# Gate and up products of two chunks moved into the attention's last stages, with those stages reordered

## The chip, the cores and the metric

The kernel runs on one core of a Trainium2 chip. The metric is the time of one execution on the device, in microseconds (us); several executions are timed, and their median is compared. One more execution is recorded by the hardware profiler.

## What is computed

A decoder layer on two batches of 512 tokens with 1024 features: `x` gets the result of a state-space mixer, then of a quantized product with a context, then of a quantized feed-forward. The last two matter here:

```
def layer_end(x, ctx, s1, z1, s2, z2, w_gate, w_up, w_down):     # after the mixer
    q1 = fake_quant(layernorm(x), s1, z1)                        # 8-bit codes with a fixed scale
    q2 = fake_quant(ctx, s2, z2)
    x = x + q1 @ q2                                              # per batch: 512 x 1024 by 1024 x 1024
    n = quant_rows(layernorm(x))                                 # scale per row: max|.| / 127
    gate = n @ quant_rows(w_gate).T                              # 2752 outputs
    up = n @ quant_rows(w_up).T
    h = quant_rows(silu(gate) * up)
    return x + h @ quant_rows(w_down).T
```

## The kernel before, in words

The program has three parts, one after the other, each a block of five instruction streams (TensorE, VectorE, ScalarE, GpSimd and the sync engine, which issues transfers). Streams wait for each other on semaphores, and a barrier stands between the parts. The order of work on each engine is written out by hand.

`attend` takes the 1024 tokens as 8 tiles of 128. Each tile passes four stages. A adds the mixer's result to `x` and takes row statistics. For tiles 5 to 7 the mixer's result comes straight from a projection on TensorE into the banks `bank_o`. B makes the first code: VectorE normalises, ScalarE scales (`affine`), VectorE clips and rounds, TensorE transposes it (`turn_code`), ScalarE copies that (`copy_codeT`), TensorE sums its rows and multiplies it by the context (`cross`). C adds the cross product to `x` and takes statistics again. D makes the second code: VectorE normalises and finds each row's largest value, ScalarE scales (`affine3_of`), VectorE rounds, TensorE transposes it and spreads the row scales (`turn_code3`), and ScalarE keeps both (`keep_codes`) for the feed-forward. GpSimd takes the square roots.

The table `STAGES` has a row per step of the loop; each row says which tile is in A, B, C and D. Every engine walks through the same table and does its share of the row, in an order of its own within a row: VectorE does the first step of B, then A, the rest of B, D up to the scale, C, and the last step of D. Before, the last rows are, as (A, B, C, D): (6,5,4,3), (-,6,5,4), (7,-,6,5), (-,7,-,6), (-,-,7,-), (-,-,-,7). The projection for tile 7 runs on TensorE beside rows 6 and 7 (`BESIDE`). The three first chunks of gate and up weights are brought to `wT` by six transposing transfers of the sync queue, which stand behind the store of tile 6 and go out when the last projection no longer needs that memory.

`feed_forward` cuts the 2752 gate and up outputs into 22 chunks of 128 (the last has 64). For each chunk and batch (a slot, 44 in all) TensorE makes 8 gate and 8 up products of 128x512 into two banks. VectorE scales both, ScalarE applies silu, GpSimd multiplies, ScalarE and VectorE keep the largest values. Beside that, VectorE and ScalarE quantize `w_down` in 8 pieces, loaded by ScalarE's queue (L2028) and transposed by the sync queue (L1912), in portions tied to the slots. The weights of chunk c+3 are transferred (`load_wT`, L1905) when chunk c's products are through. Behind the last slot come the scales of `h` and the product with `w_down`.

## Time and profile before

| | |
|---|---|
| median of 3 runs | 1603.15 us (1601.87 to 1603.41) |
| profiled execution, its own time | 1614.99 us |
| its span, first to last instruction | 1613.2 us |
| TensorE matmul busy | 1379.2 us (85%) |
| VectorE busy | 1317.2 us (82%) |
| ScalarE busy | 936.2 us (58%) |
| GpSimd busy | 930.9 us (58%) |
| mean granted TensorE clock | 0.952 |

The table gives totals over the whole span. Where the engines differ from stage to stage, the stretches further down say more. PE is TensorE (PEld its weight loads), DVE VectorE, ACT ScalarE, POOL GpSimd, SP the sync engine; a q behind a name is that engine's queue of issues. Lines (L1949) are those of the kernel before. A granted clock of 1.00 is 2.4 GHz, 0.50 is 1.2 GHz. Buffer numbers are left out of the names: `code` is the first or the second code, `xn` either normalised tile, and `wout` is a large buffer of which `wT` is a part. The attention ends, and the feed-forward begins, at about 1345.6 us.

### The profile page before, as it was taken

To read this page: it belongs to the slowest core of one execution; us is meant where nothing else is said; L and a number is where in the kernel's file an instruction comes from. 1 tells how busy PE (TensorE), PEld (TensorE's weight loads), DVE (VectorE), ACT (ScalarE), POOL (GpSimd) and SP (SyncE) were. 2 spreads that over 40 slices of the span, in tenths; PEclk is the share of its full clock that TensorE was granted. 3 is DMA by queue.
4 is the path that set the end of the run, shared out by engine and by line. 5 is a ranking of instruction groups with operands and counts; after the bars stand their busy time and mean duration, and the time that the engine had idled before them with its cause. 6 is when DMAs were issued, how large, how long until landed. Compare 5 with 4: busy or idle time off the path is not lost. (4 is left out here: it accounts for less than half of the span.)

```text
span 1613.2 us, 17993 instructions
## 1 busy us (share of the span) xinstructions
PE 1379.2 (85%) x5576; PEld 719.2 (45%) x5576; DVE 1317.2 (82%) x1640; ACT 936.2 (58%) x1377; POOL 930.9 (58%) x767
## 2 busy tenths in 40 slices
PE   6998677788888877898899898898989967997798
PEld 3443244444444444464464454454434433443443
DVE  6585899999999988999899999999348655766684
ACT  1212467768868855878678878765432223665660
POOL 0000497988988968899989999998101002332200
PEclk9999799999999997989999999999999988998899
DMA  7598243443443432436887574664672123699404
GB/s 284 178 357 300 71 144 111 149 150 112 174 125 137 178 102 98 151 118 208 293 290 246 184 255 171 208 213 182 241 274 84 47 66 117 155 156 188 90 14 168
DMA packets 158796, 273.82 MB, mean 170 GB/s; under 512 B 76944, under 2 KB 94480, under 8 KB 153136
## 3 DMA queue, kind: packets, MB, share of 16 engines
q1 hardware_dynamic: 153232, 241.52, 46.2%
q10 hardware_dynamic: 5472, 31.20, 5.8%
q8 instruction: 43, 0.70, 0.2%
q14 instruction: 49, 0.40, 0.1%
HBM read 216.51 MB, written 39.12 MB: 158 GB/s over the span
## 5 line engine op out<-in xcount | busy, mean ns | idle before, releaser
L1253 DVE TENSOR_TENSOR_SCAN states<-decay,states 128x512 f32<-128x512 f32 x500 | 597.9, 1216 | 17.3 <-ACT decay L900 16.9
L900 ACT ACTIVATE decay<-delta,chan_sb 128x512 f32<-128x512 f32 x500 | 344.0, 690 | 225.0 <-DVE states L1253 222.7
L697 PE MATMUL turn<-ident,states 128*128 128x128 f32 x2048 | 325.4, 287 | 141.0 <-DVE states L1253 123.9
L697 PEld LDWEIGHTS turn<-ident,states 128*128 128x128 f32 x2048 | 253.4, 146 | 401.4 <-DVE states L1253 194.8
L1267 DVE SCALAR_TENSOR_TENSOR acc<-turn,pn,acc 128x512 f32<-128x512 f32 x360 | 264.8, 735 | 31.5 <-PE turn L697 30.1
L1086 POOL TENSOR_TENSOR states<-wout,sx 128x512 f32<-128x512 f32 x172 | 213.6, 1278 | 15.0 <-DVE wout L1240 15.0
L1086 POOL TENSOR_TENSOR states<-du,sx 128x512 f32<-128x512 f32 x172 | 213.4, 1275 | 0.1
L1107 POOL TENSOR_TENSOR acc<-acc,part 128x512 f32<-128x512 f32 x120 | 153.4, 1278 | 26.1 <-ACT part L910 26.1
L1949 PE MATMUL bank<-codes,wout 128*128 128x512 bf16 (+1 forms) x704 | 156.4, 386 | 10.2 <-DMA wout<-wq_scratch 9.2
L679 PE MATMUL bank_g<-wout,codes 128*128 128x512 f32 x256 | 132.6, 604 | 0.0
L605 PE MATMUL bank_u<-wout 128*128 128x512 f32 x224 | 113.5, 622 | 6.1 <-DVE wout L1185 3.5
L1949 PEld LDWEIGHTS bank<-codes,wout 128*128 128x128 bf16 (+1 forms) x704 | 70.0, 100 | 96.4 <-DMA wout<-wq_scratch 9.7
L1086 POOL TENSOR_TENSOR states<-du,b_more 128x512 f32<-128x512 f32 x84 | 104.5, 1278 | 0.0
L1086 POOL TENSOR_TENSOR states<-wout,b_more 128x512 f32<-128x512 f32 x84 | 104.4, 1283 | 0.0
L605 PE MATMUL bank_s<-wout 128*128 128x512 f32 x208 | 102.3, 605 | 0.2 <-DVE wout L1185 0.2
L679 PE MATMUL bank_s<-wout,codes 128*128 128x512 f32 x192 | 98.3, 594 | 0.0
L1671 POOL TENSOR_TENSOR rstd<-rstd,mhalf 128x1 f32<-128x1 f32 x16 | 13.4, 838 | 147.0 <-DVE rstd L1703 147.0
L910 ACT ACTIVATE part<-turn,pn 128x512 f32<-128x512 f32 x120 | 80.8, 673 | 16.3 <-PE turn L697 16.3
L1130 POOL TENSOR_TENSOR rs<-rs,mhalf 128x12 f32<-128x12 f32 x2 | 4.5, 2273 | 143.9 <-DVE rs L1216 143.9
L2071 POOL TENSOR_TENSOR hid<-gs,wout 128x512 f32<-128x512 f32 (+1 forms) x29 | 36.9, 1273 | 83.1 <-DVE wout L2107 81.2
L1114 POOL TENSOR_TENSOR y_out<-y_out,gbuf 128x512 f32<-128x512 f32 x32 | 40.7, 1271 | 60.0 <-ACT y_out L925 58.4
L840 ACT ACTIVATE wout<-wout,rnd,row_scales 128x512 f32<-128x512 f32 (+1 forms) x88 | 70.7, 804 | 0.0
(233 smaller groups left out, 2136.0 us busy)
## 6 DMA issues: line engine op xcount, KB each, us to landing
wout<-in_woutT SPq DMA_DIRECT2D x64, 512.0 KB, 5.0
sx<-bt_scratch SPq DMA_DIRECT2D x86, 256.0 KB, 3.7
codes<-in_wg SPq DMA_DIRECT2D x8, 2048.0 KB, 9.9
ubuf<-u_scratch SPq DMA_DIRECT2D x16, 1024.0 KB, 7.1
wout<-in_w_gate SPq DMA_DIRECT2D x26, 512.0 KB, 4.9
wout<-in_w_up SPq DMA_DIRECT2D x26, 512.0 KB, 4.9
raw_d<-in_w_down ACTq DMA_DIRECT2D x8, 1376.0 KB, 7.3
b_more<-bt_scratch SPq DMA_DIRECT2D x42, 256.0 KB, 3.7
```

Source lines behind the costliest of these rows:

```text
L605: last = pe.matmul(u_bank(i)[:, :], w_ring[:, i % 2, k * P:k * P + P], xT[:, k, b * L:b * L + L], start=(k == 0), stop=(k == KC - 1))
L679: mm = pe.matmul(gate_bank(G, j)[:, :], wg_buf[:, k, j * P:j * P + P], xT[:, k, b * L:b * L + L], start=(k == 0), stop=(k == KC - 1))
L697: last = pe.transpose(turn[t % 2][:, j * P:j * P + P], hbuf[:, s % 4, j, t * P:t * P + P], ident[:, :])
L840: act.activation(v, v, ACT.Identity, bias=rnd[0:n, 0:1], scale=keep.iw[0:n, u % 2, c:c + 1])\
L900: act.activation(decay_place(q), delta[:, G % 2, j, :], ACT.Exp, scale=a_col(GD * (G % GROUPS) + j, n)).then_inc(dA_done, 1)
L910: act.activation(part[:, k % 2, :], turn[ZT % 2][:, :], ACT.Copy, scale=pn[:, G // GROUPS, ZT, c:c + 1]).then_inc(part_done, 1)
L1086: pool.tensor_tensor(hbuf[:, s % 4, j, :], du[G % 2][:, j, :], b_row[s % 3], ALU.mult).then_inc(dbu_done, 1)
L1107: pool.tensor_tensor(a, a, part[:, k % 2, :], ALU.add).then_inc(part_added, 1)
L1114: pool.tensor_tensor(y, y, gbuf[:, j, :], ALU.mult).then_inc(y_done, 1)
L1253: dve.tensor_tensor_scan(h, decay_place(q), h, 0.0, ALU.mult, ALU.add).then_inc(scan_done, 1)
L1267: dve.scalar_tensor_tensor(a, state, pn[:, G // GROUPS, t, c:c + 1], a, ALU.mult, ALU.add)\
L1949: last = pe.matmul(banks(c, b)[0:r, :], wT[:, c % WT, m, k, 0:r], keep.codes[:, k, b * L:b * L + L], start=(k == 0), stop=(k == KC - 1))
```

## The change

The first two chunks of batch 0 need only the codes of tiles 0 to 3, which are kept some time before the attention ends. `feed_products(c)` makes their gate and up products inside `attend`, chunk 0 ahead of tile 7's first turn and chunk 1 ahead of its second turn, into four banks that now belong to both parts (`keep.front`); these are the banks of the projections. In `feed_forward` the banks of batch 0 are these four, batch 1 has the other four, and TensorE makes chunks 0 and 1 for batch 1 alone. `made(k)` says how many product groups of the feed-forward itself must be done for slot k. The last rows of `STAGES` become (-,6,5,4), (-,-,-,5), (7,-,-,-), (-,7,6,-), (-,-,7,6), (-,-,-,7). On ScalarE, `affine3_of` moves ahead of `copy_codeT` in a row. On the sync queue the stores of tiles 5 and 6 move behind the six transfers of weights, with tile 7's.

```diff
-    starts = list(range(NT - 1)) + [None, NT - 1] + [None] * 3
-    STAGES = [tuple(starts[i - lag] if i >= lag else None for lag in range(4)) for i in range(len(starts))]
+    STAGES = [tuple(i - lag if i >= lag else None for lag in range(4)) for i in range(NT - 1)]
+    STAGES += [(None, 6, 5, 4), (None, None, None, 5), (7, None, None, None), (None, 7, 6, None), (None, None, 7, 6),
+               (None, None, None, 7)]
...
-        bank_o = [[ctx.enter_context(nc.psum_tensor(f"bank_o{i}{half}", [P, 512], F32)) for half in range(2)]
-                  for i in range(2)]
+        bank_o = [[keep.front[2 * i + half] for half in range(2)] for i in range(2)]
...
-            for i in range(2, NT - 1):
+            for i in range(2, NT - 3):
                 if 3 + i < NT:
                     load_x(3 + i)
                 store_x2(i)
             sp.wait_ge(out_mm, NT - FIRST)
...
-            store_x2(NT - 1)
+            for i in range(NT - 3, NT):
+                store_x2(i)
...
+            def feed_products(c):
+                pe.wait_ge(x1_done, NT)
+                pe.wait_ge(codes_kept, TT)
+                pe.wait_ge(wT_in, 32 * WT)
+                for m in range(2):
+                    for k in range(KC):
+                        pe.matmul(keep.front[2 * m + c][:, :], keep.wT[:, c, m, k, :], keep.codes[:, k, 0:L],
+                                  start=(k == 0), stop=(k == KC - 1))
...
+                if STAGES[i][0] == NT - 1:
+                    feed_products(0)
+                elif STAGES[i][3] == NT - 1:
+                    feed_products(1)
...
                 if tb is not None:
                     affine(tb)
+                if td is not None:
+                    affine3_of(td)
+                if tb is not None:
                     copy_codeT(tb)
                     if tb % TT == 0:
                         correction(tb // TT)
                     row_fix(tb)
                 if td is not None:
-                    affine3_of(td)
                     keep_codes(td)
...
-        bank = [ctx.enter_context(nc.psum_tensor(f"bank{i}", [P, 512], F32)) for i in range(8)]
+        bank = keep.front + [ctx.enter_context(nc.psum_tensor(f"bank{i}", [P, 512], F32)) for i in range(4, 8)]
...
-            return bank[4 * (c % 2) + b]
+            return bank[4 * b + c % 2]
...
-            return bank[4 * (c % 2) + 2 + b]
+            return bank[4 * b + 2 + c % 2]
...
+        def made(k):
+            return k + 1 - min(k // BATCH + 1, AHEAD)
...
-                sp.wait_ge(up_mm, 2 * (c - WT) + 2)
+                sp.wait_ge(up_mm, made(BATCH * (c - WT) + 1))
...
-                for b in range(BATCH):
+                for b in range(1 if c < AHEAD else 0, BATCH):
...
-                dve.wait_ge(gate_mm, k + 1)
+                if made(k):
+                    dve.wait_ge(gate_mm, made(k))
```

On TensorE, before, the attention ends with these rows: the second turn of tile 5 with its row scales, tile 7's first turn, row sums and cross product, and the second turns of tiles 6 and 7.

```order
L1593 MATMUL bank_t<-identb,code 128x128 x8
L1596 MATMUL bank_b<-ident,s 128x128
L1557 MATMUL bank_t<-identb,code 128x128 x8
L1574 MATMUL bank_b<-ones,codeT 128x1 x8
L1585 MATMUL bank_p<-states,codeT 128x512 x16
L1593 MATMUL bank_t<-identb,code 128x128 x8
L1596 MATMUL bank_b<-ident,s 128x128
L1593 MATMUL bank_t<-identb,code 128x128 x8
L1596 MATMUL bank_b<-ident,s 128x128
```

Now the two blocks of 16 products into `front` stand among them.

```order
L1595 MATMUL bank_t<-identb,code 128x128 x8
L1598 MATMUL bank_b<-ident,s 128x128
L1607 MATMUL front<-codes,wout 128x512 x16
L1559 MATMUL bank_t<-identb,code 128x128 x8
L1576 MATMUL bank_b<-ones,codeT 128x1 x8
L1587 MATMUL bank_p<-states,codeT 128x512 x16
L1595 MATMUL bank_t<-identb,code 128x128 x8
L1598 MATMUL bank_b<-ident,s 128x128
L1607 MATMUL front<-codes,wout 128x512 x16
L1595 MATMUL bank_t<-identb,code 128x128 x8
L1598 MATMUL bank_b<-ident,s 128x128
```

The first block moved in behind tile 5's second turn, the second between tile 6's and tile 7's second turns; nothing else changed places.

On ScalarE, before, the rows (-,6,5,4) and the start of (7,-,6,5) read: first scaling of tile 6, its transposed code and row sums, second scaling of tile 4, its kept codes and scales, second scaling of tile 5.

```order
L2012 ACTIVATE code_d<-raw_d,row_scales 128x1024
L2023 ACTIVATE us<-hid 128x512
L2018 ACTIVATE gs<-gs 128x512
L2012 ACTIVATE code_d<-raw_d,row_scales 128x1024
L2012 ACTIVATE code_d<-raw_d,row_scales 128x704
L2023 ACTIVATE wout<-hid 128x512
L2028 DMA raw_d<-in_w_down 128x2752
```

Now the second scaling of tile 4 comes ahead of tile 6's transposed code.

```order
L2032 ACTIVATE code_d<-raw_d,row_scales 128x1024
L2043 ACTIVATE us<-hid 128x512
L2038 ACTIVATE gs<-gs 128x512
L2032 ACTIVATE code_d<-raw_d,row_scales 128x1024
L2032 ACTIVATE code_d<-raw_d,row_scales 128x704
L2043 ACTIVATE wout<-hid 128x512
L2048 DMA raw_d<-in_w_down 128x2752
```

The scaling (`xn` from `xn,scalars,inv`) moved up by two places; that of tile 5 still stands behind the kept codes of tile 4.

At the feed-forward's start TensorE had these rows: all products in one run, for the last chunk 64 wide.

```order
L1949 MATMUL bank<-codes,wout 128x512 x672
L1949 MATMUL bank<-codes,wout 64x512 x32
```

Now it starts with 32 products into the banks of batch 1, and batch 0 and 1 alternate from there.

```order
L1969 MATMUL bank<-codes,wout 128x512 x32
L1969 MATMUL front<-codes,wout 128x512 x16
L1969 MATMUL bank<-codes,wout 128x512 x16
L1969 MATMUL front<-codes,wout 128x512 x16
L1969 MATMUL bank<-codes,wout 128x512 x16
```

The 32 products of batch 0 that stood in the first 64 are gone from here.

## Rows read from the trace of the kernel before

**Rows 1.** Windows: us, busy us (x instructions) per engine, granted clock, DMA share, GB/s.

```profile
1311.20:1345.60 34.40, 11.09 (x63) 6.42 (x63) 20.93 (x37) 10.60 (x14) 2.90 (x3) 0.65 0.32 77
1345.60:1451.00 105.40, 105.38 (x480) 47.24 (x480) 72.92 (x101) 58.51 (x82) 35.67 (x28) 0.98 0.76 158
1451.00:1460.20 9.20, 0.02 (x1) 0.00 (x1) 0.24 (x1) 0.00 (x0) 0.00 (x0) 0.71 0.90 121
1460.20:1511.20 51.00, 51.00 (x224) 22.73 (x224) 37.99 (x52) 34.03 (x47) 16.83 (x14) 0.95 0.75 164
```

**Rows 2.** Lines by shape, 1345 to 1500 us: feed-forward's products; busy, mean ns, idle before.

```profile
L1949 PE MATMUL bank<-codes,wout 128*128 128x512 bf16 x654 | 145.5, 386 | 10.2 <-DMA wout<-wq_scratch 9.2 <-PEq L1391 1.0
```

**Rows 3.** Timeline of TensorE, 1285 to 1346 us: start, length, work, idle before, releaser.

```profile
1291.21 13.90 PE L1542 MATMUL bank_o<-wout,yT 128*128 128x512 f32 x32
...
1319.87 1.04 PE L1593 MATMUL bank_t<-identb,code 128*128 128x128 bf16 x8 [8.64 <-DVE code L1767]
1320.69 0.74 PE L1596 MATMUL bank_b<-ident,s 128*128 128x128 f32 x2
1324.77 1.04 PE L1557 MATMUL bank_t<-identb,code 128*128 128x128 bf16 x8 [3.34 <-DVE code L1733]
...
1327.16 5.94 PE L1585 MATMUL bank_p<-states,codeT 128*128 128x512 bf16 x16
...
1343.06 1.03 PE L1593 MATMUL bank_t<-identb,code 128*128 128x128 bf16 x8 [9.23 <-DVE code L1767]
...
1345.62 105.39 PE L1949 MATMUL bank<-codes,wout 128*128 128x512 bf16 x480 [1.00 <-PEq L1391]
```

**Rows 4.** Timeline of VectorE in the attention's last 40 us.

```profile
1308.49 0.69 DVE L1767 TENSOR_SCALAR code<-xn 128x1024 bf16<-128x1024 f32 x1 [6.53 <-ACT xn L1638]
1309.10 1.28 DVE L1715 TENSOR_TENSOR xr<-bank_o,xr 128x512 f32<-128x512 f32 x2
...
1312.05 0.81 DVE L1754 TENSOR_SCALAR xn<-xr,mv,rstd 128x1024 f32<-128x1024 f32 x1
...
1323.29 0.69 DVE L1729 TENSOR_SCALAR xn<-xn 128x1024 f32<-128x1024 f32 x1 [2.76 <-ACT xn L1629]
...
1333.14 0.75 DVE L1743 SCALAR_TENSOR_TENSOR fix<-bank_p,rowfix,corr 128x512 f32<-128x512 f32 x1 [3.68 <-PE bank_p L1585]
...
1338.54 0.81 DVE L1754 TENSOR_SCALAR xn<-xr,mv,rstd 128x1024 f32<-128x1024 f32 x1 [0.66 <-POOL rstd L1671]
...
1342.31 0.69 DVE L1767 TENSOR_SCALAR code<-xn 128x1024 bf16<-128x1024 f32 x1 [1.31 <-ACT xn L1638]
```

**Rows 5.** Timeline of ScalarE in the same stretch.

```profile
1307.23 1.23 ACT L1638 ACTIVATE xn<-xn,scalars,inv 128x1024 f32<-128x1024 f32 x1
...
1311.91 0.27 ACT L1651 ACTIVATE sx<-bank_b 128x128 f32<-128x128 f32 x1
```

**Rows 6.** Source L1524: the attention's transfers of weights; issue in ns, landing in us.

```profile
L1524 SPq DMA_TRANSPOSE wout<-wq_scratch x6: 1289/1310/1505, 1317.8 to 1324.8; - x6
...
DMA to landing us min/median/max: 3.4/3.8/3.9
```

**Rows 7.** Windows: the cross product of tile 7, and the feed-forward's start.

```profile
1327.00:1331.80 4.80, 4.80 (x19) 1.78 (x20) 0.77 (x2) 1.39 (x2) 0.00 (x0) 0.50 0.13 29
...
1345.60:1348.90 3.30, 3.28 (x8) 1.16 (x9) 1.04 (x4) 0.00 (x0) 0.00 (x0) 0.50 0.71 234
```

**Rows 8.** Timeline of VectorE in the feed-forward: gate products of slots 2 and 3.

```profile
1356.09 0.75 DVE L2093 SCALAR_TENSOR_TENSOR gs<-bank,row_scales,sx 128x512 f32<-128x512 f32 x1 [0.98 <-PE bank L1949]
...
1359.54 0.75 DVE L2093 SCALAR_TENSOR_TENSOR gs<-bank,row_scales,sx 128x512 f32<-128x512 f32 x1 [0.38 <-PE bank L1949]
```

**Rows 9.** Source L2028, 1345 to 1347 us: two loads of w_down, landing in us.

```profile
DMA to landing us min/median/max: 5.7/7.1/8.6
```

**Rows 10.** Source L1905, 1436 to 1440 us: two transfers of one chunk's weights.

```profile
DMA to landing us min/median/max: 7.8/14.7/21.6
```

**Rows 11.** Source L2028, 1438 to 1440 us: one load of w_down.

```profile
DMA to landing us min/median/max: 20.8/20.8/20.8
```

More of the change, by code:

```diff
@@ L15 @@
 BATCH, L, H = 2, 512, 1024
+AHEAD = 2
 TOK = BATCH * L
@@ L1927, in _ @@
                     turn_wd(t)
-            sp.wait_ge(up_mm, 2 * OC)
+            sp.wait_ge(up_mm, made(SLOTS - 1))
             for i in range(2):
@@ L2094, in scale_products @@
                     .then_inc(gate_scaled, 1)
-                dve.wait_ge(up_mm, k + 1)
+                if made(k):
+                    dve.wait_ge(up_mm, made(k))
                 if k >= UR:
@@ L2196, in program @@
             nc.sbuf_tensor("row_scales", [P, 3, 2, OC], F32) as rows, nc.sbuf_tensor("scalars", [P, 16], F32) as sc:
+        front = ExitStack()
         with nc.sbuf_tensor("states", [P, 4 * GD * L], F32) as states:
@@ L2200, in program @@
                   yT_dram, attn_dram)
+            keep.front = [front.enter_context(nc.psum_tensor(f"front{i}", [P, 512], F32)) for i in range(4)]
             attend(nc, keep, x, yT_dram, attn_dram, context, wq_dram, x2_dram)
-        feed_forward(nc, keep, wq_dram, w_down, x2_dram, out)
+        with front:
+            feed_forward(nc, keep, wq_dram, w_down, x2_dram, out)
 def laid_out(inputs):
```

## The prediction

> **What bounds the kernel now.** I read the busy time by stretch first, then the idle time ahead of the feed-forward's products, then the timelines of the attention's last stages, engine by engine. [Rows 1] show the stretches that matter: the attention's drain (34.4 us, in which TensorE works 11.09), the feed-forward's first 105.4 us (TensorE busy 105.38), a hole of 9.2 us, and 51.0 us that are full again. [Rows 2] say what the feed-forward's products waited for: 10.2 us over 654 of them, 9.2 of it the hole (a transfer of weights) and 1.0 at the start; never a bank, never VectorE. So TensorE sets the pace there: a product taken out shortens the kernel, and the drain ahead has room for it. In the drain TensorE waits for VectorE's codes: [rows 3] have it idle 8.64, 3.34 and 9.23 us, and [rows 4] show VectorE waiting in turn for ScalarE (6.53, 2.76) and TensorE (3.68): a chain of latencies, in which only the order of things counts.
>
> The profiled execution has a span of 1613.2 and a time of 1614.99 us, 1.8 of it around the span; that is 11.84 above the median of 1603.15. The hole is most of the difference, so I take it for an accident of this execution: a transfer took 21.6 us to land [rows 10] where its like takes 3.4 to 3.9 [rows 6]. Nothing in my sum comes from the hole, so I subtract the sum from the median.
>
> **Products that leave the feed-forward.** Gate and up of chunks 0 and 1 for batch 0: four groups of 8, so 32 of 704 products. VectorE takes up the gate products of two successive slots at 1356.09 and 1359.54 [rows 8], so 16 products take 3.45 us at the full clock, and 32 take 6.9. Term 1: **-6.9 us**. What is asked of the rest: VectorE has slot 0 at once and three more within 6.9 us; a slot is three instructions of about 0.7 us, so it is level again by about slot 5. The new numbering of banks costs nothing: as many groups, each bank reused two chunks later as before, and none was waited for [rows 2]. If that cover were gone, a slot's 2.1 us would be the price.
>
> **The clock at the start.** The first 8 products ran at a granted clock of 0.50 (1.2 GHz), 3.28 us of work [rows 7], for half of 3.45 at 2.4 GHz. TensorE had just been idle 9.23 us [rows 3]. In the change a block of 16 products runs shortly before, then only the turn of tile 7 and the handover. Term 2: **-1.6 us**, with 0 as the other bound, if the clock is still low.
>
> **The drain, step by step.** A tile's stages are A (residual), B (first code), C (cross product's residual) and D (second code).
> - Tile 4's second code came at 1308.49, after 6.53 us of waiting [rows 4], since ScalarE's scaling of it stood behind that stage's transposed code and ran at 1307.23 [rows 5]. With the scaling ahead, VectorE goes on some 6.5 us earlier, at 1302.0. In the stages before, this is worth nothing: TensorE is full of projections there (13.9 us of one stage, [rows 3]), and VectorE's B waits for a scaling that stands behind TensorE anyway. What covers the moved scaling is that the transposed code comes later than its operand; without that, 1.23 us a stage.
> - Tile 5's D is done at 1302.0 + 0.7 + 2.5 = 1305.2 (2.5 is 1338.54 to 1342.31 less the wait of 1.31 [rows 4]), but ScalarE still keeps tile 4's codes until 1312.2 [rows 5]. So the scaling ends at 1313.4 and the code at 1314.1; TensorE turns it then and not at 1319.87.
> - Tile 7's A, now behind that code, starts at 1314.1 and not at 1309.10: 5.0 later, and takes 2.95 as before (to 1312.05, [rows 4]). With 0.7 to 1.3 for GpSimd's root, 0.8 for B's first step, 1.3 for its scaling and 1.4 for the code, tile 7's code is ready at about 1321.7. Before it was 1323.29 + 1.4 = 1324.7. Gain 3.0.
> - The first block of 16 products waits for three things. Tile 7's residual is added by 1315.4. TensorE is through tile 5's turn at 1314.1 + 1.6 [rows 3] = 1315.7. The weights waited on the sync queue behind tile 6's store; freed of it they go out when tile 7's projection ends, at about 1305.1 (1291.21 + 13.9, [rows 3]): six issues of 1.31, the last landing 3.8 after its start [rows 6], so 1315.5. All three meet. The block takes 3.45 us at the full clock and 6.9 at half; the cross product of tile 7, also 16 products behind idle time, took 5.94 [rows 3], with 0.50 for 4.8 us of it [rows 7]. I take 5.5: it ends at about 1321.2, hidden while tile 7's code is made. Wholly at half it would cost 0.9.
> - Tile 7's cross product needs that code's turn (2.4, [rows 3], to 1324.1) and tile 6's C, which now stands behind the code on VectorE: four instructions of 0.75, to 1324.7. So it starts at 1324.7 and not at 1327.16, takes 3.45 to 5.94, and ends at 1328.2 to 1330.6, for 1333.1.
> - VectorE meanwhile does the rest of C and D of tile 6: 1321.7 + 4.7 + 0.7 to 1.3 + 2.5 = 1329.6 to 1330.2 (4.7 is 1333.14 to 1338.54 less 0.66, [rows 4]). Tile 7's C then starts at about 1330, for 1333.14. Only behind it, at 1330 + 4.7 + 0.7 = 1335.4, is tile 6's second code ready.
> - TensorE turns that code (1.6, to 1337.0) and then runs the second block, to 1340.5 (full clock), 1342.5 (as the first block) or 1343.9 (half). Tile 7's second code, ready at 1335.4 + 2.5 + 1.3 + 0.7 = 1339.9, waits for it: **the second block is on the path**. So its turn is at 1342.5, for 1343.06. From that turn to the first product 2.56 us went by [rows 3]; I take 0.2 off, as transposes of 1.03 us at half clock get faster.
> Term 3: **-0.8 us**; with a full clock -2.8, with half +0.8.
>
> Twice the trace shows 0.50 for work behind idle time [rows 7]. Here the Trainium skill speaks against the change: "TensorE: Matmul & The Clock Gate", Part 1, has it that the throttled state is the default and that activity releases it. The trace agrees with it so far; by that rule alone short blocks behind idle time run slow throughout, which is rival 4 below.
>
> **Sum:** -6.9 - 1.6 - 0.8 = -9.3 us; bounds -6.1 (both blocks and the start at half clock) and -11.3. 1603.15 - 9.3 = **1593.8 us**.
>
> **Rivals.**
> - Rival 1, early weights collide (0.16). Chunk 3's weights go out when chunk 0 of batch 1 is through, 3.5 us into the feed-forward; before, all of chunk 0 had to be through. Two loads of w_down, issued at its start, land 5.7 and 8.6 us later [rows 9]. So what ran behind them now runs beside them. TensorE wants chunk 3 at 13.8 us: from the second issue, at 4.8, that is 9.0. Quiet landings [rows 6] leave 5. A landing of 12 us costs 3 and leaves a gain of 6: 1597 (0.09). One of 21.6 [rows 10], which came beside a load of w_down that itself took 20.8 [rows 11], costs 12.6, and 2.7 for the clock (51.0 us for 224 products in [rows 1], less 224 x 3.45 / 16): 9.3 - 15.3, slower by 6.0, **1609.2** (0.07). The sign turns at about 16 us. For it: the coincidence is built into the order. Against: such a landing is rare in the trace.
> The skill's "DMA: Bandwidth & Descriptors", section "Issuing engines are not separate DMA queues", says that transfers started by different engines interleave on the same 16 DMA engines. [Rows 10, 11] agree: a weights' transfer of the sync queue and a load of ScalarE's were slow together.
> - Rival 2, the feed-forward gives it back (0.09). ScalarE's work on w_down could be what ends the phase; then term 1 shrinks to some 1 to 4 us: 1600.6 (0.05 faster, 0.04 same). Against: TensorE is never idle outside the hole [rows 2], and that work is issued slot by slot, so it moves along.
> - Rival 3, the drain pays for it (0.05): weights that land 5 us late hold up tile 7's turn and all behind it, with the second block at half clock: -6.9 + 5 + 0.8, so 1602.0, the same. Against: [rows 6].
> - Rival 4, half clock throughout (0.10): 1603.15 - 6.1 = 1597.0, still faster. Against: the clock did rise within the cross product of tile 7, whose last part ran faster.
>
> **How the numbers follow.** 0.2% is 3.2 us, about what a measurement of this kernel can tell from no change. Forecast 0.60; rival 1 0.09 and 0.07; rival 2 0.05 and 0.04; rival 3 0.05; rival 4 0.10. Faster: 0.60 + 0.09 + 0.05 + 0.10 = 0.84; same: 0.04 + 0.05 = 0.09; slower: 0.07. The range starts at the sum's better bound, 1603.15 - 11.3 = 1591.8, less 0.3 for the scatter of the runs, and ends at 1599.5: it takes in rival 4, the mild form of rival 1 and the better part of rival 2. Rival 3, the rest of rival 2 and the bad form of rival 1 lie above.
>
> **What the changed profile would show.** Two blocks of 16 products ahead of tile 7's two turns: the first near 1315.7 and over before tile 7's code, the second ending some 2.5 us after tile 7's second code. Six transposing transfers at 1305, not 1317.8. Tile 7's cross product near 1324.7; the feed-forward's first product near 1344.8, at the full clock; then 672 products without idle time. Wrong would be: the first block past 1318, TensorE waiting for chunk 3's weights some 14 us into the feed-forward, a granted clock of 0.50 at its start, or ScalarE's work on w_down reaching into the tail behind the products.

## The result and the profile after

| | median | runs |
|---|---|---|
| before | 1605.44 us | 13 (1601.74 to 1609.69) |
| changed kernel | 1595.98 us | 13 (1590.88 to 1609.58) |

The ratio is 0.9959 with a 95% interval of 0.9940 to 0.9978: faster by 6.6 us of 1605, between 3.5 and 9.6; the medians alone lie 9.5 apart. The kernel before stood 2.3 us higher here than in the three runs against which the sum was made; counted from 1605.44, the predicted -9.3 would be 1596.1.

First a correction to the section on the change. The two pieces of ScalarE's order printed there come from the feed-forward and show nothing of the change; these are the rows that their sentences describe. Before:

```
L1629 ACTIVATE xn<-xn,scalars 128x1024
L1645 ACTIVATE codeT<-bank_t 128x1024
L1634 ACTIVATE rowfix<-bank_b,scalars 128x1
L1638 ACTIVATE xn<-xn,scalars,inv 128x1024
L1649 ACTIVATE codes<-bank_t 128x8x128
```

and now, with the second scaling (`xn` from `xn,scalars,inv`) ahead of the transposed code:

```
L1644 ACTIVATE xn<-xn,scalars 128x1024
L1653 ACTIVATE xn<-xn,scalars,inv 128x1024
L1660 ACTIVATE codeT<-bank_t 128x1024
L1649 ACTIVATE rowfix<-bank_b,scalars 128x1
L1664 ACTIVATE codes<-bank_t 128x8x128
```

The profiled execution of the changed kernel took 1608.46 us, one of its longest. Its page gives the span and TensorE's total (busy us, share, instructions):

```profile
span 1606.7 us, 17968 instructions
...
PE 1380.3 (86%) x5550; PEld 720.4 (45%) x5576; DVE 1316.4 (82%) x1640; ACT 935.2 (58%) x1377; POOL 934.0 (58%) x767
```

TensorE does the same work as before (1380.3 against 1379.2 us); what can change is its idle time and its clock. I cut each trace at the same four marks on TensorE: the end of tile 7's projection, the first and the last gate or up product of the feed-forward, and the first product with `w_down`. "Drain" is from the first mark to the second, "products" from the second to the third, "tail" from the third to the fourth. The columns "again" and "loads" are from experiments told below.

| us | before | after | before again | after again | before, loads moved | after, loads moved |
|---|---|---|---|---|---|---|
| projection ends at | 1305.1 | 1309.0 | 1307.1 | 1308.2 | 1306.2 | 1309.6 |
| drain | 40.51 | 37.72 | 40.71 | 38.98 | 40.69 | 38.17 |
| products | 165.57 | 156.85 | 155.66 | 145.32 | 154.18 | 145.35 |
| of that idle in holes | 9.18 | 7.22 + 1.87 | 1.27 + 0.20 | 0 | 0 | 0 |
| tail | 16.93 | 18.14 | 19.46 | 16.82 | 16.24 | 15.38 |
| span | 1613.2 | 1606.7 | 1606.5 | 1594.2 | 1601.5 | 1593.9 |

The profiled pair differs by 6.5 us: drain -2.8, products -8.7, tail +1.2, and +3.9 and -0.1 from ahead of and behind these marks. The +3.9 has nothing to do with the change: the attention's first turn starts at 1199.69 before and at 1203.63 after, and from there to the projection's end both take 105.4 us, so that the new order is worth nothing up to there, as the prediction had it. The column "after again" is the same program as "after"; its span is 12.5 us shorter, 11.5 of it in the products: the holes, and the lower clock behind the first of them.

TensorE's timeline of the drain answers to [rows 3]: start, length, work, idle time before and what ended it.

```profile
1318.00 0.62 PE L1595 MATMUL bank_t<-identb,code 128*128 128x128 bf16 x8 [2.86 <-DVE code L1784]
...
1320.09 6.35 PE L1607 MATMUL front<-codes,wout 128*128 128x512 bf16 x15 [1.20 <-DMA wout<-wq_scratch]
1326.28 0.61 PE L1559 MATMUL bank_t<-identb,code 128*128 128x128 bf16 x8
...
1328.22 3.61 PE L1587 MATMUL bank_p<-states,codeT 128*128 128x512 bf16 x16
1338.24 1.03 PE L1595 MATMUL bank_t<-identb,code 128*128 128x128 bf16 x8 [6.41 <-DVE code L1784]
...
1339.60 2.77 PE L1607 MATMUL front<-codes,wout 128*128 128x512 bf16 x6
1342.58 2.18 PE L1607 MATMUL front<-codes,wout 128*128 128x512 bf16 x9 [0.22 <-issue]
1344.60 0.61 PE L1595 MATMUL bank_t<-identb,code 128*128 128x128 bf16 x8
...
1346.74 3.61 PE L1969 MATMUL bank<-codes,wout 128*128 128x512 bf16 x16 [1.26 <-PEq L1393]
```

The first block runs from 1320.09 to 1326.28 and the second from 1339.60 to 1344.60. The waits of 8.64, 3.34 and 9.23 us of [rows 3] are now 2.86, 0 and 6.41, the last one ahead of tile 6's second turn, and 1.20 for weights is new. The prediction named a first block past 1318 as a sign of being wrong. It starts at 1320.09, but the whole attention lies 3.9 us later here: counted from the projection's end it starts at 11.1 us, where 10.6 was predicted. From the projection's end (1309.03) the first product of the feed-forward is 37.71 us away, where 39.7 was predicted (1344.8 less 1305.1) and 40.51 stood before.

VectorE's timeline answers to [rows 4]:

```profile
1317.25 0.69 DVE L1784 TENSOR_SCALAR code<-xn 128x1024 bf16<-128x1024 f32 x1 [7.86 <-ACT xn L1653]
...
1323.68 0.70 DVE L1746 TENSOR_SCALAR xn<-xn 128x1024 f32<-128x1024 f32 x1 [1.31 <-ACT xn L1644]
1324.41 0.69 DVE L1750 TENSOR_SCALAR code<-xn 128x1024 bf16<-128x1024 f32 x1
...
1332.82 0.75 DVE L1760 SCALAR_TENSOR_TENSOR fix<-bank_p,rowfix,corr 128x512 f32<-128x512 f32 x1
...
1342.39 0.69 DVE L1784 TENSOR_SCALAR code<-xn 128x1024 bf16<-128x1024 f32 x1 [1.31 <-ACT xn L1653]
```

Tile 7's first code (1324.41, done 1325.10) is ready 16.07 us behind the projection, for 19.6 before and 16.6 predicted. It is ready before TensorE is: the turn at 1326.28 waits for the first block, 1.2 us. This costs nothing, since VectorE does not come to tile 7's cross product before 1332.82, and that was through at 1331.83. Tile 7's second code is done at 1343.08, and its turn at 1344.60 waits 1.5 us for the second block.

The transfers of weights that answer to [rows 6], with who waited for them:

```profile
L1525 SPq DMA_TRANSPOSE wout<-wq_scratch x6: 1289/1310/1358, 1309.1 to 1315.9; - x6
...
  PE front L1607: 1.2, 1
...
DMA to landing us min/median/max: 3.7/4.1/4.5
```

They start at 1309.1, right behind the projection, and land a little slower than before (3.7 to 4.5 us for 3.4 to 3.9), so that the first block waits 1.2 us for the last one.

The windows answer to [rows 7]: first block, tile 7's cross product, second block, first products of the feed-forward (span; busy PE, PEld, DVE, ACT, POOL; granted clock; DMA share; GB/s).

```profile
1320.00:1326.50 6.50, 6.36 (x19) 2.45 (x21) 4.39 (x9) 1.24 (x1) 0.55 (x1) 0.56 0.08 31
1328.20:1331.90 3.70, 3.63 (x23) 1.48 (x19) 2.93 (x6) 0.26 (x1) 0.55 (x1) 1.00 0.37 142
1339.60:1344.60 5.00, 4.78 (x16) 1.99 (x16) 2.10 (x4) 2.14 (x3) 0.00 (x0) 0.69 0.00 0
1346.70:1350.30 3.60, 3.56 (x17) 1.69 (x18) 3.11 (x7) 1.42 (x2) 0.00 (x0) 1.00 0.74 239
```

The granted clock stands third from the right. From top to bottom: the first block is mostly at 1.2 GHz (0.56), the cross product 1.8 us behind it at 2.4, the second block, behind 6.41 us of idle time, in between (0.69), the feed-forward's start at 2.4, where [rows 7] have 0.50.

TensorE in the feed-forward (a line is one slot, the first line two; rows left out up to the last one are all 3.4 or 3.6 us long, without idle time):

```profile
1346.74 7.07 PE L1969 MATMUL bank<-codes,wout 128*128 128x512 bf16 x31 [1.26 <-PEq L1393]
1353.65 3.62 PE L1969 MATMUL front<-codes,wout 128*128 128x512 bf16 x16
...
1360.56 3.62 PE L1969 MATMUL front<-codes,wout 128*128 128x512 bf16 x16
...
1439.98 3.62 PE L1969 MATMUL bank<-codes,wout 128*128 128x512 bf16 x16
1450.82 5.86 PE L1969 MATMUL front<-codes,wout 128*128 128x512 bf16 x16 [7.22 <-DMA wout<-wq_scratch]
...
1496.53 3.61 PE L1969 MATMUL front<-codes,wout 128*64 128x512 bf16 x16 [1.87 <-DVE gs L2114]
```

Two holes: 7.22 us at 1443.60, waiting for weights, and 1.87 us at 1494.66, waiting for a bank that VectorE had not read. The slot behind the first hole takes 5.86 instead of 3.62 us, as the clock has fallen. The first hole answers to [rows 10, 11]; here are its two transfers of weights and, 0.7 us behind the second of them, ScalarE's load of `w_down`:

```profile
L1925 SPq DMA_TRANSPOSE wout<-wq_scratch x2: 1232/1270/1309, 1429.8 to 1431.1; - x2
...
  PE front L1969: 7.2, 1
...
DMA to landing us min/median/max: 8.2/14.0/19.7
...
L2048 ACTq DMA_DIRECT2D raw_d<-in_w_down x1: 352/352/352, 1431.8 to 1431.8; - x1
...
  DVE row_scales L2101: 11.5, 1
...
DMA to landing us min/median/max: 19.0/19.0/19.0
```

19.7 us for weights and 19.0 us for the load, which [rows 10, 11] had as 21.6 and 20.8. It is the same place of the program: the fourth of the six loads that ScalarE issues after the start (1439.15 before, 1431.77 now), between a chunk's last transfer of weights on the sync queue and the transpose of `w_down` behind it.

The second hole follows a slow load too, the sixth, issued at 1475.77, which took 10.8 us to land. The chain that ended last shows the transpose of `w_down` issued beside it, which took 13.3 us where this trace's others, that of the first hole aside, took 5.1 to 10.2; then ScalarE's work behind it, and the gate products that VectorE read late (start, length, what):

```profile
1476.60 13.33 DMA wout<-code_d
1490.01 1.15 ACT code_d L2032
...
1495.63 0.76 DVE gs L2114
```

### The profile page after: what moved, and what is told of

It is laid out like the page before. It is cut to its first block and busy times, and to the rows that moved or that the text cites. A ratio compares the mean times of both kernels' runs of the same rounds, so it can differ in the third digit from the quotient of the medians.

```text
span 1606.7 us, 17968 instructions
## 1 busy us (share of the span) xinstructions
PE 1380.3 (86%) x5550; PEld 720.4 (45%) x5576; DVE 1316.4 (82%) x1640; ACT 935.2 (58%) x1377; POOL 934.0 (58%) x767
## 5 line engine op out<-in xcount | busy, mean ns | idle before, releaser
L1969 PE MATMUL front<-codes,wout 128*128 128x512 bf16 (+1 forms) x314 | 74.1, 388 | 9.4 <-DMA wout<-wq_scratch 7.2
L1969 PE MATMUL bank<-codes,wout 128*128 128x512 bf16 (+1 forms) x345 | 78.9, 379 | 1.6 <-PEq L1393 1.3
```

What stands on the lines that cost most here:

```text
L1969: last = pe.matmul(banks(c, b)[0:r, :], wT[:, c % WT, m, k, 0:r], keep.codes[:, k, b * L:b * L + L], start=(k == 0), stop=(k == KC - 1))
```

## The experiments

Three questions were open. How much of the gain belongs to the products and how much to the order? Is the hole an accident, as I had put it, or made by the program? And does the second block's place matter?

**The order alone.** `AHEAD = 0`, both blocks out:

```diff
-AHEAD = 2
+AHEAD = 0
...
-                if STAGES[i][0] == NT - 1:
-                    feed_products(0)
-                elif STAGES[i][3] == NT - 1:
-                    feed_products(1)
```

> The change without the two blocks of products: stages, ScalarE's order, the sync queue's order and the shared banks stay, and the feed-forward makes all 704 products. D is the time from the end of tile 7's projection to the feed-forward's first product (before 40.5, changed 37.7), F from there to the last gate or up product (before 165.6 with a hole of 9.2, changed 156.9 with a hole of 7.2). My theory, that the reorder is worth 2 to 3 us of drain by itself and the products the rest: D 37.5 to 39, the first products at a granted clock of 0.50, F as before, ratio to the kernel before 0.998 to 0.999. Rival, the reorder is all of the gain and the products only change places: ratio 0.996. Other rival, the reorder is worth nothing without the blocks, since they keep the clock up: D 40 or more, ratio 1.000.

Measured 1605.76 us, ratio 1.0003 (0.9982 to 1.0025): no gain to be seen. Its profiled run has a drain of 37.26 us, so 3.3 came off there; but the 16 products at the start of the feed-forward take 6.37 us, and there is a hole of 5.83. The expected gain, a ratio of 0.998 to 0.999, is neither shown nor excluded.

**The products alone**, in the old order (`STAGES` as before, `affine3_of` behind `copy_codeT`):

```diff
-    STAGES = [tuple(i - lag if i >= lag else None for lag in range(4)) for i in range(NT - 1)]
-    STAGES += [(None, 6, 5, 4), (None, None, None, 5), (7, None, None, None), (None, 7, 6, None), (None, None, 7, 6),
-               (None, None, None, 7)]
+    starts = list(range(NT - 1)) + [None, NT - 1] + [None] * 3
+    STAGES = [tuple(starts[i - lag] if i >= lag else None for lag in range(4)) for i in range(len(starts))]
```

> The two blocks with the stages and ScalarE's order of before (the early transfers of weights stay, since the first block needs them). The first block then stands ahead of tile 5's second turn, which it holds up by some 2 us; the second ahead of tile 7's second turn, in 9 us of idle time. My theory: D 41 to 43, F 157 with the hole and the clock at 1.00 from the start, ratio 0.996 to 0.997. Rival, the reorder is all of the gain: ratio 0.999 to 1.001. Other rival, the feed-forward gives the products back at its end, where ScalarE's work on w_down is late: F 162 or more.

1600.45 us, 0.9978 (0.9952 to 1.0005). TensorE's timeline shows what became of the blocks (the first block, tile 5's turn behind it, the feed-forward's start):

```profile
1318.53 6.24 PE L1606 MATMUL front<-codes,wout 128*128 128x512 bf16 x16 [4.17 <-DMA wout<-wq_scratch]
1324.60 0.61 PE L1594 MATMUL bank_t<-identb,code 128*128 128x128 bf16 x8
...
1348.68 3.57 PE L1966 MATMUL bank<-codes,wout 128*128 128x512 bf16 x8 [1.00 <-PEq L1392]
```

The drain is 40.44 us, as before: in the old order both blocks lie in idle time, though the first holds up tile 5's turn. Its products take 152.41 us with holes of 3.17 and 0.67 in them. The feed-forward starts at half clock, with 5.78 us of idle time ahead of the last turn: 3.57 us for 8 products. So by the trace the products can be had without the new order; by the time it is not shown, as the interval takes in 1. What the order adds is a shorter drain and, with the block right ahead of the last turn, the full clock.

**One block, and the second block earlier.** In the first kernel chunk 0 alone is made ahead:

```diff
-AHEAD = 2
+AHEAD = 1
...
-                elif STAGES[i][3] == NT - 1:
-                    feed_products(1)
```

> The change with the first block alone; chunk 1 of batch 0 is made in the feed-forward. My theory: tile 7's second turn no longer waits for the second block (1.5 us), but the start is at half clock again: D 36.5 to 37.5, F 3.5 longer for 16 products and 1.6 for the clock, so 3 to 4 us slower than the change, ratio 0.998. Rival, the blocks in the drain cost there what they save later: same as the change, 0.996.

In the other the second block stands ahead of tile 6's second turn:

```diff
-                elif STAGES[i][3] == NT - 1:
+                elif STAGES[i][3] == NT - 2:
```

> The change with its second block moved ahead of tile 6's second turn, right behind tile 7's cross product, where TensorE is idle for 6.4 us. My theory: the second block leaves the path, tile 7's second turn starts when its code is ready, D 36.2 to 37; but TensorE is then idle before the feed-forward and may start at half clock (+1.6 in F). So 1.5 us faster than the change to 0.5 slower, ratio 0.995 to 0.996. Rival, the second block's place does not matter because VectorE's chain sets the drain's end: D 37.7.

One block: 1599.57 us, 0.9969 (0.9936 to 1.0002); drain 37.25, so the first block costs nothing beside the 37.26 of the order alone. Second block earlier: 1595.76 us, 0.9942 (0.9915 to 0.9968); drain 37.34, in a profiled execution that was the longest of its twelve (1614.97 us). Both start the feed-forward at half clock. The holes blurred what was to be told apart: 1.89 us in the one profiled run (a wait for a bank), 6.54 and 10.02 in the other (waits for weights), each behind a load of `w_down` that landed in 11 to 22 us.

**The loads off ScalarE's queue.** Of eight traces with ScalarE's loads (those of before and after, the four above, and the two repetitions below) seven have at least one load that landed in 10.8 to 21.8 us. These nine loads were each issued 0.3 to 0.9 us behind a chunk's last transfer of weights and 0.4 to 1.1 us ahead of the transpose of `w_down`, both on the sync queue. Three loads at the same places, but 0.0, 0.1 and 1.0 us behind the weights, landed in 7.2 to 7.7, and seven close between two transfers of weights in 6.1 to 8.0. So the sync queue itself was made to issue the load, right behind that transpose, in the kernel before, in the changed one, in the order alone, and with half of the second block moved ahead of tile 6's turn:

```diff
                 sp.dma_start(wdT[:, 0:OC, t * P:t * P + P], code_d[:, :], transpose=True).then_inc(wd_turned, 16)
+                if t + 2 < JT:
+                    sp.dma_start(raw_d[:, t % 2, :], w_down[t * P + 2 * P:t * P + 3 * P, :]).then_inc(wd_load[t % 2], 16)
...
-                for t in wd_last(k):
-                    if t + 2 < JT:
-                        load_wd(t + 2)
```

> The kernel before, with one edit: the loads of w_down from the third piece on are issued by the sync engine right behind that engine's transposing transfer of the piece two earlier, not by ScalarE. In six traces so far a load of w_down took 10 to 22 us whenever ScalarE issued it within 1.0 us behind a chunk's last weights and within 0.8 us ahead of the piece's turn, and 6 to 8 us otherwise; the weights issued beside it were late by as much, and TensorE had a hole of up to 10 us. Theory: it is that coincidence, so with a fixed order no landing is over 12 us, TensorE has no hole over 1 us, the runs scatter less, and the ratio to the kernel before is 0.994 to 0.998. Rival: the transposing transfers are slow by themselves: landings of 15 us and more stay, ratio 1.000. Other rival: the loads come too late for VectorE and it waits for them: ratio 1.001 or more.

> The changed kernel with the same edit of the loads of w_down. Theory, that the change is worth 6.9 (products) + 1.6 (clock at the start) + 2.8 (drain) = 11.3 us, of which the holes at varying places hide and blur a part: median 10 to 12 us below the kernel before with that edit, D 37.7, F 147 to 149. Rival, the feed-forward gives some of it back at its end whatever the loads do: 6 to 8 us below.

> The reorder alone (no blocks of products ahead of the feed-forward, which makes all 704) with the same edit of the loads of w_down. Theory: the 3.2 us that its drain is shorter show in the time once the holes are gone: 2 to 4 us below the kernel before with that edit, 7 to 9 above the changed kernel with it. Rival, by the reorder-only run without the edit (1.0003): no gain, the drain's gain is lost in the feed-forward.

The last of the four has, beside these lines, gate products ahead of tile 6's turn and up products ahead of tile 7's (the new argument picks which):

```diff
+                elif STAGES[i][3] == NT - 2:
+                    feed_products(1, range(1))
                 elif STAGES[i][3] == NT - 1:
-                    feed_products(1)
+                    feed_products(1, range(1, 2))
```

> The changed kernel with the same edit of the loads of w_down, and with the second block cut in two: its 8 gate products right behind tile 7's cross product, ahead of tile 6's second turn, its 8 up products where the whole block stood. Theory: the block leaves the path (1.5 us) and TensorE still works shortly before the feed-forward: D 36.3 to 37.0, first products at a granted clock of 1.00, 1 us below the changed kernel with that edit. Rival: D stays 37.3, as VectorE's chain ends the drain, and nothing is gained.

| with the loads on the sync queue | median us | against before (1606.35 us) |
|---|---|---|
| before | 1603.37 | 0.9977 (0.9953 to 1.0001) |
| order alone | 1601.16 | 0.9968 (0.9947 to 0.9990) |
| changed kernel | 1590.99 | 0.9916 (0.9888 to 0.9944) |
| second block halved | 1591.18 | 0.9913 (0.9887 to 0.9940) |

In the changed kernel the loads, and the weights of that stretch, land like this:

```profile
L1934 SPq DMA_DIRECT2D raw_d<-in_w_down x6: 579/580/583, 1389.0 to 1472.4; - x6
...
DMA to landing us min/median/max: 6.3/6.4/6.8
...
L1925 SPq DMA_TRANSPOSE wout<-wq_scratch x27: 1207/1310/4822, 1383.8 to 1474.3; - x27
...
DMA to landing us min/median/max: 3.5/4.7/8.4
```

No moved load takes over 6.8 us, no transfer of weights over 8.4. The feed-forward's products, grouped by shape (busy us, mean ns, idle time before), are then without a hole in the kernel before

```profile
L1951 PE MATMUL bank<-codes,wout 128*128 128x512 bf16 x672 | 147.2, 382 | 1.0 <-PEq L1391 1.0
```

and in the changed one:

```profile
L1971 PE MATMUL bank<-codes,wout 128*128 128x512 bf16 x336 | 75.8, 379 | 1.3 <-PEq L1393 1.3
L1971 PE MATMUL front<-codes,wout 128*128 128x512 bf16 x304 | 68.7, 379 | 0.0
```

The only idle time left is the handover at the start, 1.0 and 1.3 us. This pair shows the change by itself: drain 40.69 to 38.17 (-2.5), products 154.18 to 145.35 (-8.8), tail 16.24 to 15.38 (-0.9), together -12.2; the medians differ by -12.4. (The spans of the two traces differ by 7.6 alone: in the changed kernel's execution the attention began 3.5 us later, and 1.2 more passed behind the tail.) In the order alone the drain is 37.14, 3.5 less than in the kernel before, and the median 2.2 less, a difference that these runs cannot tell from none. These rows show where 1.0 us of the 3.5 goes: tile 6's and tile 7's second turns and the start of the feed-forward, with 16 products in 6.32 us for 3.62 at the full clock.

```profile
1336.60 1.03 PE L1595 MATMUL bank_t<-identb,code 128*128 128x128 bf16 x8 [5.46 <-DVE code L1780]
...
1341.49 1.03 PE L1595 MATMUL bank_t<-identb,code 128*128 128x128 bf16 x8 [3.33 <-DVE code L1780]
...
1344.07 6.32 PE L1967 MATMUL front<-codes,wout 128*128 128x512 bf16 x16 [1.00 <-PEq L1393]
```

In the kernel before with the loads moved they take 5.35:

```profile
1346.88 5.35 PE L1951 MATMUL bank<-codes,wout 128*128 128x512 bf16 x16 [1.00 <-PEq L1391]
```

**Both kernels again, and the queue or the order.** The last four ran on another chip, with before at 1605.28 us. Two are unchanged, to see what an identical program gives.

> The kernel before once more, with a second trace. Theory, that the hole comes when ScalarE's load of w_down falls between a chunk's last weights and the piece's turn, and that its size changes from execution to execution: ratio 1.000, one load of 10 us or more in the trace, with a hole that is not 9.2 us. Rival, the hole belongs to this kernel at a fixed size: 9 us again.

> The changed kernel once more, with a second trace. Theory: ratio 0.994 to 0.997; D 37.2 to 38.2; one or two slow loads of w_down again, and behind the second one ScalarE's codes late, so that TensorE waits for banks some 2 us near the end of the products. Rival, the second slow load was an accident of the first trace: one slow load, no wait for banks.

The kernel before, against itself, came to 1610.05 us and 1.0024 (1.0004 to 1.0045): two groups of runs of one program stand 0.24% apart, so a difference of that size decides nothing here. The changed kernel came to 1596.02 us, 0.9938 (0.9917 to 0.9960), faster again and by more than that. In the trace of before the hole is back, again behind the fourth load and with another size:

```profile
1454.64 5.57 PE L1949 MATMUL bank<-codes,wout 128*128 128x512 bf16 x25 [1.27 <-DMA wout<-wq_scratch]
```

In the trace of the changed kernel it is missing, though the load was issued 1.0 us behind the weights and 0.4 ahead of the transpose:

```profile
L2048 ACTq DMA_DIRECT2D raw_d<-in_w_down x1: 334/334/334, 1432.5 to 1432.5; - x1
...
DMA to landing us min/median/max: 7.2/7.2/7.2
```

A third kernel issues the load on the sync queue ahead of the transpose, in the order that it had from ScalarE's queue:

```diff
+                if t + 2 < JT:
+                    sp.dma_start(raw_d[:, t % 2, :], w_down[t * P + 2 * P:t * P + 3 * P, :]).then_inc(wd_load[t % 2], 16)
                 sp.dma_start(wdT[:, 0:OC, t * P:t * P + P], code_d[:, :], transpose=True).then_inc(wd_turned, 16)
```

> The changed kernel with the loads of w_down on the sync engine, but ahead of the piece's turn in place of behind it: the order that was slow when ScalarE issued the load (last weights, load, turn), now on one queue. Theory A, it is two queues that get in each other's way: landings of loads 6 to 9 us, no hole, 1591, as with the load behind the turn. Theory B, it is the order by itself: loads of 10 to 20 us and holes again, 1594 or more.

1593.27 us, 0.9932 (0.9909 to 0.9956), between what the two theories had for the time, with no hole in its trace and these loads:

```profile
L1933 SPq DMA_DIRECT2D raw_d<-in_w_down x6: 332/336/578, 1380.8 to 1463.6; - x6
...
DMA to landing us min/median/max: 6.1/6.9/8.5
```

So the order by itself, load ahead of transpose, does not make the load slow. That leaves two causes which no run separates: the second queue, or the moment of issue. On one queue the load waits until the weights ahead of it are issued, and came 1.35 to 5.2 us behind their start; from ScalarE the slow ones came 0.28 to 0.91 behind it, within the 1.31 us that the sync engine needs for that issue. That the moment matters even with two queues is suggested by the load at 1.0 us, which landed in 7.2. The fourth has the whole second block ahead of tile 6's turn (the edit of the second block earlier, above) and the loads behind the transpose:

> The changed kernel with its second block ahead of tile 6's second turn and the loads of w_down behind the turns on the sync engine. Theory: D 37.1 as in the trace of that place before, the feed-forward's first products at 0.50 again, F 146.5 to 147.5; 0.5 us slower to 0.5 faster than the changed kernel with that edit of the loads (1590.99), so no difference that can be measured. Rival: the block's place is worth the 1.5 us that tile 7's second code waits: 1589.5.

1592.65 us, 0.9919 (0.9896 to 0.9942). Its drain is 37.72, and its feed-forward starts at half clock:

```profile
1344.85 7.46 PE L1971 MATMUL bank<-codes,wout 128*128 128x512 bf16 x27 [1.38 <-PEq L1393]
```

27 products take 7.46 us, where 27 at 3.45 for 16 would be 5.8; all products take 146.58 us, 1.2 more than the 145.35 with the block in its place. What the drain gains by the move, about 0.5 us, the clock takes.

## Why the prediction came out as it did

The direction, the size within its range and most steps held; one term was mis-sized, and one sentence on the hole was wrong.

- **Products that leave the feed-forward, and the clock at its start: -6.9 - 1.6 = -8.5.** Between the two traces with the loads moved, which have no holes, the products take 8.83 us less. 32 products at 3.45 for 16 are 6.9 of it, which leaves 1.9 for the clock, where 1.6 was predicted. Most of that is seen directly: the first 16 products took 5.35 us before, 1.7 more than the 3.62 at the full clock. Waits for a bank stand in four traces, each with a slow load of `w_down` ahead of them: 1.87 us in the first trace of the changed kernel, 1.89 with one block, 0.67 with the products alone, 0.20 in the kernel before again. "After again" and the six traces with the loads moved have none.
- **The drain: -0.8, measured -2.8, -1.7 and -2.5** (after against before, the same again, and with the loads moved). The working had three parts. The order was to bring tile 7's second code to 1339.9 for a turn at 1343.06, so -3.2; the order alone gave -3.4 (mean of 37.26 and 37.14, against 40.6). The first block was to be hidden; one block cost nothing. The failed step is "**the second block is on the path**", by 2.6 us, less 0.2 behind it. It is on the path, but by less: tile 7's second code waited 1.5 us for its turn in the first trace and 2.4, 1.3 and 1.1 in the three others with the block in this place (after again, the loads moved, the load first). The drain with it is 38.2 on average (37.72, 38.98, 38.17 and 37.99) against 37.2 without: 1.0 in place of 2.4. Three things made it smaller. Tile 6's second code, behind which the block stands, was turned 29.2 us behind the projection in the first trace and 29.7 to 29.9 in the others, not 30.3; VectorE waited only 0.44 to 0.67 us for GpSimd's root, where I had put 0.7 to 1.3. The block ran in 5.1 us on average (4.6 to 5.8), not 5.5. And from tile 7's turn to the first product 2.14 us went by, for 2.58 in the order alone, so 0.4 less and not 0.2.
- **The hole: "I take it for an accident of this execution".** To leave it out of the sum was right, as it hits both kernels. But it is no accident of one execution. The slow load recurs, in five of eight traces at the fourth load and else at the third or the sixth, with holes from nothing to some 10 us, and how the program issues its transfers makes it: a load from ScalarE's queue between a transfer of weights and a transpose of `w_down` that follow each other on the sync queue. That moving the issue takes it away is shown: six kernels with the load on the sync queue, one of them with the load ahead of the transpose as before, have no moved load over 8.5 us and no hole. Whether the second queue does it or the moment of issue is open. The moment also tells the executions apart: all nine slow loads came 0.28 to 0.91 us behind the weights, the three quick ones at these places 0.01, 0.07 and 0.99; no run set that moment on purpose. The hole's changing size is probably part of the scatter from run to run: twelve runs of the kernel before with the loads moved lie within 8.4 us, 28 without within 18.1. That scatter is larger than the terms that I had added up to tenths.
- **Two queues.** The Trainium skill, "DMA: Bandwidth & Descriptors", section "Issuing engines are not separate DMA queues", says that initiating transfers on several engines only saves the time of the issuing sequencer. By that alone, moving the load's issue to the sync engine should change little. Here it took landings of up to 21.8 us down to at most 8.5 in the same order of issue, and the measurement decides. As the moment of issue moved along with the queue, this does not show that the issuing engine as such made the difference.
- **Rival 1, early weights collide.** The collision that it describes happens: chunk 3's weights go out 3.7 us into the feed-forward, beside the two loads, and land late.

```profile
L1925 SPq DMA_TRANSPOSE wout<-wq_scratch x2: 1344/2762/4181, 1350.4 to 1351.8; - x2
...
DMA to landing us min/median/max: 6.8/7.3/7.8
```

The second was issued at 1351.8 and landed 7.8 us later, at 1359.6; TensorE takes chunk 3 up at 1360.56. Of the margin 0.9 us was left, and nothing was waited for. The dear form of this rival, a landing of some 20 us, did come, but at another place and in the kernel before as well.
- **Rival 2** showed mildly, only in traces with slow loads (the waits for banks above), and in the kernel before as well. **Rival 3** is refuted by the drain, 1.7 to 2.8 us shorter. **Rival 4**, half clock throughout, is refuted by the clock column, 1.00 in the cross product and at the feed-forward's start. The start is at 1.00 in all four traces of this place of the block; the cross product is not always (0.70 in "after again", 0.68 with the loads moved). "TensorE: Matmul & The Clock Gate", Part 1, of the Trainium skill has activity as what releases the throttle, and the runs agree: where a block, or half of one, stands right ahead of the last turn the start runs at the full clock (1.00), and where 3.82 us of idle time stand there (the last kernel) at half (0.57 in its first 3.45 us).

Put together: without the holes the change is worth 12.2 us, where 9.3 was predicted; 1.7 of the difference is the drain, 0.3 the products, 0.9 a tail that I had not counted on and whose length differs from trace to trace (15.4 to 19.5). In the pair as it is the holes take part of it back, in an amount that changes from run to run: 6.6 by the ratio, 9.5 by the medians. The best version is the changed kernel with the loads on the sync queue, 1590.99 us and 0.9916 of before; halving the second block shortens the drain of the profiled run by 1.0 us (37.14), but the median (0.9913) doesn't tell the two apart.

## What to carry to other kernels

Work moved into idle time ahead of a phase can pay twice: here 6.9 us by the work itself, and 1.9 besides, most or all of it because the phase behind it started at the full clock. Where exactly such a block stands, a little on the path or in a gap, made no difference here that could be measured. A hole in a trace that "its like" doesn't have should be looked for at the same place in a second execution before it is called an accident: if it recurs there with another size, look for what the program does at that place. And before two versions are compared by less than such a hole, take the hole away in both.

## What the runs showed of the hardware

A load of 1376 KB issued on ScalarE's queue 0.28 to 0.91 us behind a transposing transfer of weights on the sync queue, and 0.4 to 1.1 us ahead of the transpose of `w_down` there, took 10.8 to 21.8 us to land (nine loads in seven of eight traces), and the transfer of weights ahead of it 11.7 to 22.5. At 0.01, 0.07 and 0.99 us such a load landed in 7.2 to 7.7, and between two transfers of weights in 6.1 to 8.0. Issued on the sync queue, ahead of that transpose or behind it, it took 6.0 to 8.5 (36 loads in six traces). The time of a block of 16 products depended on what ran before: 3.6 us right behind other products at the full clock, 4.3 to 6.4 behind idle time.
